# Queue and order of the row loads, mask work and stores in a two-layer sandwich kernel

## The diff under test

The x loads of stage 2 are issued by GpSimd, each half chunk with one of eight new semaphores; the first weight tile's loads now stand ahead of them in the same queue. The loop over chunks becomes a function, and the mask work of tiles 0 and 1 is recorded between its calls. The loads and stores of stages 4 and 6 move from ScalarE's stream to SyncE's, in the same order among themselves.

```diff
                       4: xslots, 5: w1slots, 6: moq(0), 7: moq(1)}
-        p2_sems = ["dX0", "dX1", "dX2", "dX3", "dO0", "dO1", "dO2", "dO3"]
-        for c in range(TC):
+        p2_sems = ["dP0", "dP1", "dP2", "dP3", "dP4", "dP5", "dP6", "dP7"]
+
+        def rec_p2_chunk(c):
             slots = p2_slotmap[c]
             sk = "a" if c % 2 == 0 else "b"
             pr = c % 2
             half_toks = []
...
-                semn = slots[h][1] or p2_sems[(2 * c + h) % 8]
+                semn = p2_sems[(2 * c + h) % 8]
                 sl = pr * 2 + h
                 w = ([apply_tok[c - 6], sqh_tok[(c - 6, h)]] if c >= 6 else [])
                 def fd(e, c=c, h=h, ap_slot=ap_slot):
                     return e.dma_start(out=ap_slot,
                                       in_=i_x[c * 128:(c + 1) * 128, h * HALF:(h + 1) * HALF])
-                t_d = E("scalar", fd, waits=w, inc=semn, amt=16)
+                t_d = E("gpsimd", fd, waits=w, inc=semn, amt=16)
                 xdma_tok[(c, h)] = t_d
...
-        fm_ready = tr_done[TC - 1][-1]
...
+        rec_weight_casts(0, i_bw)
+        rec_p2_chunk(0)
+        rec_p2_chunk(1)
         rec_mask_pieces(0); rec_mask_cvt(0)
+        rec_p2_chunk(2)
+        rec_mask_gbm(0)
+        rec_mask_tt_half(0, 0); rec_mask_tt_half(0, 1)
+        rec_p2_chunk(3)
         rec_mask_pieces(1); rec_mask_cvt(1)
-        rec_mask_gbm(0); rec_mask_gbm(1)
+        rec_p2_chunk(4)
+        rec_p2_chunk(5)
+        rec_mask_gbm(1)
+        rec_p2_chunk(6)
+        rec_p2_chunk(7)
+        fm_ready = tr_done[TC - 1][-1]
...
-        rec_weight_casts(0, i_bw)
-        rec_mask_tt_half(0, 0); rec_mask_tt_half(0, 1)
...
-                td[h] = E("scalar", fdx, waits=xw[h], inc=slots[h][1], amt=16)
+                td[h] = E("sync", fdx, waits=xw[h], inc=slots[h][1], amt=16)
...
-                xm_tok[(i, h)] = E("scalar", lambda e, i=i, h=h, ap_slot=slots[h][0]: e.dma_start(
+                xm_tok[(i, h)] = E("sync", lambda e, i=i, h=h, ap_slot=slots[h][0]: e.dma_start(
...
-                td[h] = E("scalar", fdx, waits=xw[h] + [xm_tok[(i, h)]],
+                td[h] = E("sync", fdx, waits=xw[h] + [xm_tok[(i, h)]],
...
-                y_tok[(i, h)] = E("scalar", lambda e, i=i, h=h, ap_slot=slots[h][0]: e.dma_start(
+                y_tok[(i, h)] = E("sync", lambda e, i=i, h=h, ap_slot=slots[h][0]: e.dma_start(
```

More of the change, by code:

```diff
@@ L128, in build_program @@
                           "dX2", "dX3", "dO0", "dO1", "dO2", "dO3",
+                          "dP0", "dP1", "dP2", "dP3", "dP4", "dP5", "dP6", "dP7",
                           "dE", "dB", "sT", "sV", "sA")}
@@ L415, in rec_mains, with p2_guard @@
                     post_i_cb(i, ev_tok[seq])
+        rec_weight_casts(0, i_bw)
+        rec_p2_chunk(0)
+        rec_p2_chunk(1)
         rec_mask_pieces(0); rec_mask_cvt(0)
+        rec_p2_chunk(2)
+        rec_mask_gbm(0)
+        rec_mask_tt_half(0, 0); rec_mask_tt_half(0, 1)
+        rec_p2_chunk(3)
         rec_mask_pieces(1); rec_mask_cvt(1)
-        rec_mask_gbm(0); rec_mask_gbm(1)
+        rec_p2_chunk(4)
[4 more added lines that the diff above has]
+        fm_ready = tr_done[TC - 1][-1]
+        def p2_guard(i):
+            cs = [i // 2] + ([6] if i // 2 == 0 else ([7] if i // 2 == 1 else []))
+            g = []
+            for c in cs:
+                g += [apply_tok[c], sqh_tok[(c, 0)], sqh_tok[(c, 1)],
+                      xdma_tok[(c, 0)], xdma_tok[(c, 1)]]
+            return g
+        mo_guard = {i: p2_guard(i) for i in range(TC)}
         t_bias = E("gpsimd", lambda e: e.dma_start(out=bias_v[0:1, :], in_=i_bias[0:1, :]),
```

## What the kernel has to compute

```python
x = x + LN(LN(x) @ (weight * blockmask).T + bias)
h = LN(x)
x = x + LN(h @ W_up.T + onehot(argmax(h @ gate_w.T + expert_bias)) . (h @ lora_A.T) @ lora_B.T)
```

## The kernel as it stood

| | |
|---|---|
| three runs | 1753.3, 1788.45 (median), 1807.84 us |
| profiled execution / its span on the slowest core | 1756.34 / 1754.8 us |
| spans of the cores | 1726.7 to 1754.8 us |
| busy: PE, DVE, ACT | 63%, 33%, 22% |
| chain that ended last: PE, DMA, DVE, issue | 48%, 22%, 17%, 8% |
| granted TensorE clock, 0-300, 850-1100, 1200-1630 us | 1.00, 0.50, 1.00 |

### Profiler output for the unedited kernel

One profiled execution on the slowest core, in us unless ns is written; L12 is line 12 of the kernel. 1 busy time (PEld: TensorE's weight loads), 2 busy tenths in 40 slices (PEclk: granted clock), 3 DMA queues, 4 the chain that ended last, 5 costly groups with the idle time before them and its releaser, 6 DMA issues.

```text
span 1754.8 us, 26829 instructions; the slowest of 8 cores (1726.7 to 1754.8 us)
## 1 busy us (share of the span) xinstructions
PE 1111.8 (63%) x9240; PEld 868.8 (50%) x9240; DVE 573.7 (33%) x805; ACT 394.2 (22%) x1249; POOL 36.8 (2%) x72
## 2 busy tenths in 40 slices
PE   1121213988998999899321212799999999999000
PEld 0010102777777777777210101577777777777000
DVE  2323246465555555653544343100000000003333
ACT  2232320212222222222223323122222222222000
POOL 0000000000000000000000000000000000000000
PEclk9999999999999999999655555899999999999555
DMA  3225444677776776661233473033243243340688
GB/s 104 72 72 120 99 142 142 157 180 181 177 197 174 173 200 175 168 156 20 96 145 144 150 206 124 1 73 73 49 75 71 52 82 62 65 82 1 207 271 287
DMA packets 40001, 220.48 MB, mean 126 GB/s; under 512 B 4850, under 2 KB 4866, under 8 KB 21442
## 3 DMA queue, kind: packets, MB, share of 16 engines
q0 software_dynamic: 9488, 67.68, 21.9%
q10 hardware_dynamic: 11664, 83.89, 13.7%
q1 hardware_dynamic: 18722, 67.18, 12.0%
HBM read 252.86 MB, written 33.55 MB: 163 GB/s over the span
## 4 chain that ended last, share of the span: by engine, by line
PE 48%; DMA 22%; DVE 17%; issue 8%; ACT 4%; DVEq 1%; ACTq 1%; SPq 0%
PE pm L382 40%; DMA mring<-mw 10%; PE pt L214 5%; DMA mo<-x 4%; DVE psj_i L311 3%; DMA fm<-xmid 3%; DVE wmb L354 2%; ACT junk L514 2%; PE pm L396 2%; DMA xst<-x 2%; DVE xbst L269 1%; DMA xst<-xmid 1%; DMA wmb<-xmid 1%; DVE mo L528 1%; DMA wmb<-x 1%
## 5 line engine op out<-in xcount | busy, mean ns | idle before, releaser
L382 PE MATMUL pm<-wmb,fm 128*128 128x256 bf16 x8192 | 951.6, 275 | 48.2 <-DVE wmb L354 10.1
L382 PEld LDWEIGHTS pm<-wmb,fm 128*128 128x128 bf16 x8192 | 790.8, 99 | 186.4 <-issue 89.9
L402 ACT ACTIVATE mo<-pm 128x256 bf16<-128x256 f32 x256 | 98.5, 385 | 820.0 <-PE pm L389 446.1
L311 DVE TENSOR_REDUCE psj_i<-mring 128x32 int32<-128x1024 int32 x128 | 156.2, 1220 | 206.6 <-DMA mring<-mw 200.7
L214 PE MATMUL pt<-identb,xbst 128*128 128x128 bf16 x288 | 50.8, 289 | 228.1 <-DVE xbst L269 191.5
L185 DVE TENSOR_REDUCE st_d<-acc_s 128x1 f32<-128x16 f32 x8 | 1.4, 170 | 489.6 <-ACT junk L410 488.9
L214 PEld LDWEIGHTS pt<-identb,xbst 128*128 128x128 bf16 x288 | 24.8, 115 | 254.0 <-issue 253.9
L354 DVE TENSOR_TENSOR wmb<-wmb,bmpj 128x4096 bf16<-128x4096 bf16 x32 | 141.6, 4425 | 12.9 <-DMA wmb<-bw 9.8
L214 PE MATMUL pt<-identb,mo 128*128 128x128 bf16 x224 | 39.6, 289 | 111.6 <-DVE mo L528 103.2
L410 ACT ACTIVATE junk<-pm 128x256 bf16<-128x256 f32 x256 | 98.4, 384 | 23.7 <-ACT mo L402 0.4
L219 ACT COPY fm<-pt 128x512 bf16<-128x512 bf16 x128 | 75.1, 586 | 113.9 <-PE pt L214 113.8
(11 more groups left out here) (113 smaller groups left out, 346.5 us busy)
## 6 DMA issues: line engine op xcount, KB each, us to landing
mring<-mw SPq DMA_DIRECT2D x128, 512.0 KB, 5.0
wmb<-bw POOLq DMA_DIRECT2D x32, 1024.0 KB, 9.8
wmb<-bu POOLq DMA_DIRECT2D x32, 1024.0 KB, 8.9
mo<-x ACTq DMA_DIRECT2D x12, 1024.0 KB, 4.9
xst<-x ACTq DMA_DIRECT2D x12, 1024.0 KB, 6.2
xmid<-xst ACTq DMA_DIRECT2D x10, 1024.0 KB, 3.9
wmb<-x ACTq DMA_DIRECT2D x8, 1024.0 KB, 6.6
fm<-xmid ACTq DMA_DIRECT2D x8, 1024.0 KB, 9.6
```

What stands on the lines that cost most here:

```text
L311: return e.tensor_reduce(out=psj_i32[:, (j % 2) * 256 + pc * 32:(j % 2) * 256 + (pc + 1) * 32], in_=mring[idx % 2][:, :].rearrange("p (g w ...
L382: return e.matmul(bank[0:128, 0:NS], fm[:, k * 1024 + i * 128:k * 1024 + i * 128 + 128], wmb[j % 2][:, k * NS:(k + 1) * NS], start=(k == 0 ...
L402: return e.activation(out=mo[:, i * 4096 + j * NS:i * 4096 + (j + 1) * NS], in_=bank[0:128, 0:NS], func=AF.Identity, accum_out=acc_s[:, i ...
```

## A guess before measuring

Until 291.42 us TensorE was taken to wait for normalised rows and first masked weights, with x loads issued late by ScalarE. 1756 - 79 (matmul start) - 24 (middle normalisation and tail) = 1653 us, stated as 1660, range 1610 to 1715.

## Measured

New time over old: 0.9512, so faster.

The changed kernel takes 1671.69 us (median of 10 runs, 1668.2 to 1683.37). Its ratio to the kernel before, timed beside it, is 0.9512, 95% interval 0.9485 to 0.954: about 86 us less (0.0488 x 1763). The 1763 us are the median of ten runs of the kernel before, among them the 1788.45 and 1807.84 us given above; the ratio leaves out the executions in the slower of the chip's two states, as these two were. The profiled execution took 1670.83 us with a span of 1669.3 us on its slowest core, core 3, against 1756.34 and 1754.8.

The account below looks back on a forecast made before the run.

Parts of the forecast that it names:

- The chunk period: Stage 2: a 128-row chunk falls from 29.0 us by two serial loads, 9.85 us, to 19.2 us; eight make 153 us.
- six chunks: Stage 2 x loads: from GpSimd's queue six chunks can be requested at once.
- The start: Start of stage 2: two weight loads of 9.8 us go first, so the first chunk is there at about 29 us.
- the 20 us credited to hiding the mask work: Stage 2: 50 us of mask sums and multiplies move between chunks where VectorE idles; 30 us given back, an estimate.
- the start of the matmuls: End of stage 2: large matmuls start near 29 + 153 + 30 = 212 us instead of 291, 79 us gained.
- 15 us in stage 4: Middle normalisation: a load of 15.97 us issued about 10 us sooner, the first load about 5 us, by estimate.
- 9 at the end: Tail: the first reload, 9.25 us, is made during the matmuls; the rest of the tail stays.
- Stage 3: Matmul stages: they keep their time.
- The strongest way to the other side: Stage 2: serial x loads, 16 x 16 = 256 us, matmuls start at 326 us, kernel 1823 us; chance of slower 0.02.
- The raise to 1660 us: Whole kernel: 1653 us raised to 1660 because the runs before spread from 1753 to 1808 us.

## Afterwards

### Why the prediction came out

The forecast was 1660 us, from 1610 to 1715, and faster; measured were 1671.69 us. The main cause of the gain is that the x loads of the first stage no longer stand behind ScalarE's squares and evictions. With the loads early and the mask work left at the end, as in the kernel before, the large matmuls start at 221.6 us (mean over the cores) instead of 290.8, which is 69 us; with the mask work between the chunks too it is 65 us, of a gain of 86. The kernel with the mask work at the end takes 0.9484 of the time before, as little as the whole change. The rest of the gain lies in the last three stages.

**The chunk period was right.** The prediction took the two loads in series, 9.85 us, off the 29.0 us of a chunk and gave 19.2 us; 18.0 us were measured where no mask work lies between. (It added 4.90 and 4.95; the two loads inside that period took 4.82 and 4.90, which changes nothing.) That was the sound step: in this kernel ScalarE issued a load late because of what stood before it in its stream, and the period without the wait can be read from the chain. Not six chunks went out at once, as the prediction had it, but four: with eight semaphores for the loads the ninth was issued at 34.23 us, when the first had landed. VectorE never waited for that. It doesn't matter which of the two queues carries the loads. Recorded first in ScalarE's own stream, they gave a start at 219.2 us.

The Trainium skill, in "Trainium Kernel Development and Optimization", Key Constraints, says that DMAs issued from SyncE, ScalarE and GpSimd run on the same 16 engines, and that issuing from several of them saves only the sequencer's issue time. The trace agrees as to the queue: ScalarE's queue did as well as GpSimd's. What the change saved in the first stage was not issue time, 0.33 us for an x load on ScalarE, but the wait of an instruction behind others.

**The start was put too early.** The prediction had the first chunk at 29 us, as if the two weight loads and the x loads simply followed each other. It came at 36.8 us. GpSimd issues the second weight load only when the first has landed (2.21 + 12.45 = 14.66 us), because both count on one semaphore and the recorder makes the second wait for the first; the first x load is issued at 15.73 us, and from 16.24 us the first chunk takes another 20.5 us beside the weights and the loads issued after it.

The Trainium skill, in "DMA: Bandwidth & Descriptors", section Anatomy of one DMA — SWDGE (gpsimd) path, says that a wait for a semaphore happens on the issuing sequencer before dispatch. The trace agrees: x, which needs nothing of the weights, stands still behind that wait.

**What failed is the 20 us credited to hiding the mask work.** The prediction moved 50 us of mask work into idle time of VectorE and gave back only 30. All of it came back, and the start of the large matmuls got later by it. From one chunk's normalised rows to the next a clean chunk takes 18 us; the four that have mask work in between take 41.4, 28.2, 32.8 and 19.2 us, 49.6 us more than four clean ones. Moving the mask work to the end again made the matmuls start 4 us sooner, not 20 later. The idle time that the prediction counted on was the very wait for the loads that the same change removes; with the loads left late the interleaving does gain 31 us. With the loads early, VectorE's idle time behind the first chunk is mostly waits for ScalarE's squares. Against the kernel with the mask work at the end, these shrank by 27 us, but the waits for mask pieces grew by 9.9 us, with loads of 10.6 and 7.8 us beside the x loads, and the block-mask matmul, recorded behind a chunk's transposes, added 15.3 us, which leaves 2 us. More than that was lost at the end: the last chunk's transposes, which run beside the mask work when that comes last, now stood alone between VectorE's end and the matmuls, 7.3 us. With the block-mask matmul recorded ahead of the chunk the start moved from 225.9 to 218.6 us.

So the start of the matmuls was forecast at 212 us and came at 228.3 on the profiled core, 16 us late: 8 from the start and 20 from the hiding, less 11 that the chunks gave back (142 us for all eight without the mask work, where the prediction had 153).

**The stages 4 and 6 came near their size.** Forecast were 15 us in stage 4 and 9 at the end. With these loads and stores back in ScalarE's stream stage 4 took 11.8 us more and the last two stages 5.4 us more, as means over the cores. In stage 4 the size was right in part by luck. On the profiled core the two loads that the prediction counted cost less than the 10 and 5 us it gave them. In the kernel before VectorE waited 4.7 us for the load of 15.97 us, which was the sixth chunk's (waits from 816 to 1109.2 us); after, it waits for no load of stage 4:

```profile
DVE xst L506 <- DMA xst<-x: 4.7, 1, 4.7
```

The first load gave 2.7 us (from the last matmul of stage 3 to the first add 41.7 us before, 39.0 after). The other 5 us lie in the other chunks, which the prediction left as they were: from first add to first add they took 30.9 us on average before, 30.2 after, and 30.8 with the loads and stores moved back. In the kernel before, the issue of a store, 0.33 us, stands between an add and ScalarE's square of the same rows. The 17.5 us on the profiled core at the end are more than this change explains: in that execution of the kernel before, four cores had reloads of about 11 us where the others mostly had 7 to 9, and why is open.

**Stage 3 kept its time**, as forecast: 526.3 us before and 528.1 after as means, with cores from 517 to 533 in both; the 7.8 us lost on core 3 lie inside that spread. The strongest way to the other side, x loads of 16 us one after the other beside weights and mask, didn't come: the loads landed 25.8 us after issue, but together, and the core moved up to 377 GB/s while they were under way.

So the total came near its forecast in part by chance. For an execution like the profiled one the prediction had 1653 us, and 1670.83 were measured: the start gave 16 us less than forecast, stage 3 lost 8 inside its spread, and stages 4 to 6 gave 6 more than their 24 on the profiled core. The raise to 1660 us was made for the spread of the runs before and stands for no step of the kernel.

### What to carry to other kernels

Look at what stands before a load in the stream of the engine that issues it; loads issued ahead of their need gained 69 us here, and did so from GpSimd's queue and from ScalarE's. Look as well at what stands behind them: twelve loads at the head of ScalarE's stream, on eight semaphores, held its first square until 31.55 us, though the rows were there at 15.9. Don't credit one idle time twice: two parts of a change that each fill the same waits (69 and 31 us alone) gained 65 us together. When work is recorded between other work, follow every engine it touches; a 0.4 us matmul behind a chunk's transposes held VectorE for 7.9 us, and transposes that had run beside the moved work stood alone for 7.3.

### What the runs showed of the hardware that was not expected

TensorE's granted clock was at its upper level, 1.00, in stage 2 and at its lower, 0.50, in stage 4, at about the same busy share. Windows of the kernel after: us, busy time and instructions of PE, PEld, DVE, ACT and POOL, then granted clock, DMA share, GB/s:

```profile
100.00:150.00 50.00, 11.83 (x65) 5.61 (x65) 28.92 (x29) 17.99 (x26) 0.00 (x0) 1.00 0.17 55
...
800.00:1040.00 240.00, 56.20 (x519) 30.97 (x519) 107.86 (x327) 71.97 (x104) 2.15 (x4) 0.50 0.47 158
```

TensorE is busy 24% of the first (11.83 of 50) and 23% of the second (56.20 of 240). The first has nothing but light work ahead of it since the launch, and the records show 1.00 already from 0 to 15 us, before the first matmul; the second follows the dense matmuls of stage 3. The transposes take the same time in both; in the page's groups the first line is mostly stage 2, the second only stage 4, both with a mean of 288 ns:

```profile
L215 PE MATMUL pt<-identb,xbst 128*128 128x128 bf16 x288 | 51.4, 288 | 206.0 <-DVE xbst L271 172.3
...
L215 PE MATMUL pt<-identb,mo 128*128 128x128 bf16 x224 | 39.7, 288 | 102.2 <-DVE mo L539 93.8
```

So the lower level cost the transposes nothing that the records show. What sets the level in the two stages was not tried.
